# Mamba block and gated MLP on one core: two steps of the projection stage's schedule exchanged, one on SyncE's store queue and one on VectorE

## The chip, the cores and the metric

The kernel runs on one core of one Trainium2 chip. The core has a matrix engine (TensorE, PE in the profile), three engines for elementwise work (VectorE = DVE, ScalarE = ACT, GpSimd = POOL), and a queue engine (SyncE, SP) that here issues nearly all DMA transfers. Each engine takes its instructions strictly in the order in which they are written; semaphores join the engines. The metric is device time of one execution in microseconds (us).

## The reference, cut to what matters

The input x is 4 sequences of 2048 tokens with 256 channels. Two residual branches are added to it; the first is a Mamba block, the second a gated MLP.

```python
xz = layernorm(layernorm(x)) @ W_in          # 512 + 512 columns: xi and z
u = silu(causal_conv4(xi) + conv_b)          # 4 taps along time, per channel
dt_r, Bm, Cm = split(u @ W_xproj)            # 16, 64 and 64 columns
delta = softplus(dt_r @ W_dt + b_dt)
h[t] = h[t-1] * exp(delta[t] * A) + (delta[t] * u[t]) * Bm[t]     # the scan, 2048 steps
y[t] = h[t] . Cm[t] + u[t] * D
x = x + residual + (y * silu(z)) @ W_out
x = x + mlp(layernorm(x))                    # silu(x @ Wg) * (x @ Wu) @ Wd
```

## The kernel before, in words

The program runs four stages one after the other, with a barrier between them: normalisation, projection, scan and output. The change touches only the projection stage. That stage walks over 16 tiles of 512 tokens (four per sequence). For each tile it computes u, silu(z), delta, delta*u, B and C and writes them to DRAM, from where the scan stage reads them later. Since the scan multiplies on TensorE in bf16, delta, delta*u and B are each split into three bf16 parts whose sum is the float32 value: part 0 is a cast, part 1 a cast of what is left, part 2 what is left after that. Delta goes out as it lies (tile `dparts`, eight stores into `scratch_delta_rows`, one for each product of parts). The parts of delta*u and of B (`uparts`, `b_parts`) are first transposed by TensorE into PSUM and copied by ScalarE into `u_turn` and `b_turn`, which go out as eight stores into `scratch_u_rows` and one into `scratch_b_rows`.

The order in which every engine does this is written out by hand in one `step(i, c, b, ahead1, ahead2)` for each engine: i is the tile, c its place in its sequence, b the sequence, `ahead1` the tile i + 1 and `ahead2` the tile i + 2 (None past the last tile). Front work runs ahead of back work. What each engine does in step i:

- TensorE: `front(i+1)` (the W_in products, `p_in`), `back(i)` (the W_xproj and W_dt products, `p_bk`), `turn(i)`. Turn(i) transposes the parts that step i - 1 made, so the stage ends with an extra `turn(16)`.
- ScalarE: `front(i+1)` (four copies into `xi`, L530, and four silu into `sz`), then `dtr`, `b_in` and `c_out` from the back products, `middle(i+1)` (u = silu of the convolution, L542), the four `v` of tile i, Abs and Exp, then Ln, then `take_turns(i)` (L577 and L583), which copies what turn(i) has left in PSUM. There is one `u_turn` and one `b_turn`: `take_turns(i)` begins with `act.wait_ge(turns_stored, i * 144 + 144)`, which is met when the nine stores of `turn_stores(i - 1)` have landed.
- VectorE: `softplus(i)` (four passes over 128x2048), a cast of B (called b1 below, L655), `split(i)` (six passes: first delta, then delta*u), a cast of the rest of B, and `front(i+2)`: the four-tap convolution of tile i + 2, 4 multiplies (L607) and 12 multiply-adds (L610) of 128x512, and a copy of the last three columns for the next tile (L615). The convolution waits for ScalarE's `xi` copies of tile i + 2, which are in ScalarE's step i + 1, straight behind `take_turns(i)`.
- GpSimd: `du` (delta*u) once softplus is done, the rest of B behind b1, `dparts[:, 2]` (it signals `d3_done`), `uparts[:, 2]`, `b_parts[:, 2]`.
- SyncE: the stores, in three groups. `front_stores(i+1)`: `sz` and `u`. `turn_stores(i)`: waits for `take_turns(i)`, then nine stores. `back_stores(i)`: waits for `d3_done` of tile i, then eight stores of `dparts` and one of C.

All stores of the stage stand in SyncE's one queue. The buffers `dparts`, `sz`, `u_turn` and `b_turn` exist once, `u` and `c_out` twice.

Of the kernel before, what the change touches and what calls it, by code (L numbers as in the profile page):

```python
# [36 lines left out]
TW = 512  # L37
# [275 lines left out]
def project_stage(nc, d, xnT):  # L313

    with ExitStack() as ctx:
# [21 lines left out]
        c_out = sb("p_c_out", [P, 2, TW])  # L337
# [65 lines left out]
        @block.sync  # L403
        def _(sp):
            wx = d["W_xproj"].rearrange("(m p) n -> p m n", p=P)
            sp.dma_start(w_in[:, :, :], d["W_in"].rearrange("(k p) n -> p k n", p=P)).then_inc(weights, 16)
            sp.dma_start(w_x[:, :, 0:RANK], wx[:, :, 0:RANK]).then_inc(weights, 16)
            for r in range(4):
                at, frm = RANK + NS * r, RANK + NS * (r // 2)
                sp.dma_start(w_x[:, :, at:at + NS], wx[:, :, frm:frm + NS]).then_inc(weights, 16)  # L410
            sp.dma_start(w_dt[:, :], d["W_dt"]).then_inc(weights, 16)
            sp.dma_start(conv_w[:, :, :], d["conv_w"].rearrange("(m p) o k -> p m (o k)", p=P)).then_inc(weights, 16)
            sp.dma_start(conv_b[:, :], d["conv_b"].rearrange("(m p) -> p m", p=P),
                         allow_slow_non_contiguous=True).then_inc(weights, 16)
            sp.dma_start(b_dt[:, :], d["b_dt"].rearrange("(m p) -> p m", p=P),
                         allow_slow_non_contiguous=True).then_inc(weights, 16)

            def tile_of(dram, i):
                return dram.rearrange("(m p) t -> p m t", p=P)[:, :, bass.ds(i * TW, TW)]

            def front_stores(i, c, b):
                sp.wait_ge(in_read, i * 8 + 10)
                sp.dma_start(tile_of(d["sz"], i), sz[:, :, :]).then_inc(sz_stored, 16)
                sp.wait_ge(u_ready, i * 4 + 8)
                sp.dma_start(tile_of(d["u"], i), u[:, c % 2]).then_inc(u_stored[c % 2], 16)

            def back_stores(i, c, b):
                sp.wait_ge(d3_done, i + 2)
                for k, (_, j) in reversed(list(enumerate(COMBOS))):
                    sp.dma_start(tile_of(d["delta_rows"][k], i), dparts[:, j]).then_inc(dparts_stored, 16)  # L430
                sp.dma_start(d["C"][:, bass.ds(i * TW, TW)], c_out[:, c % 2, :]).then_inc(c_stored[c % 2], 16)

            def turn_stores(i):

                rows = bass.ds(i * TW, TW)
                sp.wait_ge(turn_read, i * 11 + 22)
                for k, (_, j) in enumerate(COMBOS):
                    sp.dma_start(d["u_rows"][rows, k, :].rearrange("(s p) q -> p s q", p=P),
                                 u_turn[:, j, :, :]).then_inc(turns_stored, 16)
                sp.dma_start(d["b_rows"][rows].rearrange("(s p) c n -> p s c n", p=P),  # L440
                             b_turn[:, :, :, :]).then_inc(turns_stored, 16)

            def step(i, c, b, ahead1, ahead2):
                if ahead1:
                    front_stores(*ahead1)
                turn_stores(i)
                back_stores(i, c, b)

            front_stores(0, 0, 0)
            over_tiles(sp, step)  # L450
            turn_stores(NT)
            for s in range(2):
                sp.wait_ge(u_stored[s], 16 * (NT // 2 + 1))
                sp.wait_ge(c_stored[s], 16 * (NT // 2 + 1))
            sp.wait_ge(sz_stored, 16 * (NT + 1))
            sp.wait_ge(dparts_stored, 16 * NCB * (NT + 1))
            sp.wait_ge(turns_stored, 144 * (NT + 2))
# [133 lines left out]
        @block.vector  # L591
        def _(dve):
            dve.sem_inc(delta_done, 1)
            nc.vector.memset(uparts[:, :, :, :], 0.0).then_inc(cleared, 1)
            nc.vector.memset(b_parts[:, :, :], 0.0).then_inc(cleared, 1)
            nc.vector.memset(xi[:, :, 0:TAPS - 1], 0.0).then_inc(xi_free, 1)
            dve.wait_ge(weights, 16 * n_weights)

            def front(i, c, b):
                dve.wait_ge(xi_free, i + 1)  # L600
                for k in range(TAPS):
                    for m in range(MI):
                        tap, wk = xi[:, m, k:k + TW], conv_w[:, m, k:k + 1]
                        if k == 0:
                            dve.wait_ge(in_read, i * 8 + 3 + m)
                            dve.wait_ge(u_ready, i * 4 + m + 1)
                            nc.vector.tensor_scalar(acc[:, m, :], tap, wk, None, ALU.mult).then_inc(conv_step, 1)  # L607
                        else:
                            dve.wait_ge(conv_step, i * 12 + (k - 1) * 4 + m + 1)
                            nc.vector.scalar_tensor_tensor(  # L610
                                out=acc[:, m, :], in0=tap, scalar=wk, in1=acc[:, m, :], op0=ALU.mult,
                                op1=ALU.add).then_inc(conv_step if k < TAPS - 1 else conv_done, 1)
                dve.wait_ge(conv_done, i * 4 + 4)
                if c + 1 < TPB:
                    nc.vector.tensor_copy(xi[:, :, 0:TAPS - 1], xi[:, :, TW:TW + TAPS - 1]).then_inc(xi_free, 1)  # L615
                else:
                    nc.vector.memset(xi[:, :, 0:TAPS - 1], 0.0).then_inc(xi_free, 1)

            def softplus(i):

                dve.wait_ge(exp_done, i + 1)
                dve.wait_ge(d3_done, i + 1)
                nc.vector.tensor_scalar(w1[:, :, :], ex[:, :, :], 1.0, None, ALU.add).then_inc(w1_done, 1)
                dve.wait_ge(w1_done, i + 1)
                nc.vector.scalar_tensor_tensor(out=ex[:, :, :], in0=w1[:, :, :], scalar=1.0, in1=ex[:, :, :],
                                               op0=ALU.subtract, op1=ALU.subtract).then_inc(tail_done, 1)
                dve.wait_ge(tail_done, i + 1)
                dve.wait_ge(ln_done, i + 1)
                nc.vector.tensor_tensor(lw[:, :, :], lw[:, :, :], ex[:, :, :], ALU.subtract).then_inc(log_done, 1)
                dve.wait_ge(log_done, i + 1)  # L630
                nc.vector.scalar_tensor_tensor(out=lw[:, :, :], in0=v[:, :, :], scalar=0.0, in1=lw[:, :, :],  # L631
                                               op0=ALU.max, op1=ALU.add).then_inc(delta_done, 1)

            def split(i):
                for src, rest, parts, free, first, whole, one, left, two in (
                        (lw, w1, dparts, (dparts_stored, i * (16 * NCB) + 16 * NCB), delta_done, i + 2, d1_done, dr_done,
                         d2_done),
                        (du, du_rest, uparts, (turned, i * 8 + 8), du_done, i + 3, u1_done, ur_done, u2_done)):
                    dve.wait_ge(first, whole)
                    dve.wait_ge(*free)  # L640
                    nc.vector.tensor_copy(parts[:, 0], src[:, :, :]).then_inc(one, 1)
                    dve.wait_ge(one, i + 1)
                    if rest is du_rest:
                        dve.wait_ge(u3_done, i + 1)
                    nc.vector.tensor_tensor(rest[:, :, :], src[:, :, :], parts[:, 0], ALU.subtract).then_inc(left, 1)
                    dve.wait_ge(left, i + 1)
                    nc.vector.tensor_copy(parts[:, 1], rest[:, :, :]).then_inc(two, 1)

            def step(i, c, b, ahead1, ahead2):

                softplus(i)
                dve.wait_ge(back_read, i * 7 + 9)
                dve.wait_ge(turned, i * 8 + 8)
                dve.wait_ge(b3_done, i + 1)
                nc.vector.tensor_copy(b_parts[:, 0], b_in[:, :]).then_inc(b1_done, 1)  # L655
                split(i)
                dve.wait_ge(br_done, i + 2)
                nc.vector.tensor_copy(b_parts[:, 1], b_rest[:, :]).then_inc(b2_done, 1)
                if ahead2:
                    front(*ahead2)  # L660

            front(0, 0, 0)
            front(1, 1, 0)
            over_tiles(dve, step)
# [640 lines left out]
```

## Time and profile before

| | |
|---|---|
| median of 3 runs | 6525.91 us (6525.4 to 6528.38) |
| profiled execution | 6525.4 us, span 6523.6 us |
| normalisation stage | about 0 to 163 us |
| projection stage | about 163 to 1042.5 us |
| scan stage, then output stage | from 1042.5 us to the end |
| busy over the span | PE 92%, DVE 86%, ACT 51%, POOL 32% |

The shares of busy time are those of the scan stage, which takes most of the span; in the projection stage they are lower on every engine. A timeline row gives the start, the duration, the engine, the source line, the operation with the tile written and the tile read, the count, and in brackets how long the engine had been idle before it and what released it. SPq rows are DMA issues; how long the transfer takes to land is given by the DMA view.

### The profile page before, as it was taken

The numbers are of one execution on the slowest core, as the hardware profiler recorded it, in microseconds if no ns is written. First come the engines' busy times: TensorE is split into PE (matmuls) and PEld (weight loads), VectorE is DVE, ScalarE is ACT, GpSimd is POOL, SyncE is SP. The second block draws the span as 40 slices with busy tenths as digits, with TensorE's granted clock in tenths as the row PEclk, the third lists the DMA queues.
The fourth block names the chain that finished last, engine by engine and source line by source line (L and its number), as shares of the span: only waits on it lengthen the run. The fifth ranks groups of instructions, "written<-read, shape, count | busy, mean of one in ns | idle before, by whom it ended". The sixth has DMA issues, their size and how long they took to land. (4 is left out here: it accounts for less than half of the span.)

```text
span 6523.6 us, 156332 instructions
## 1 busy us (share of the span) xinstructions
PE 5986.6 (92%) x46272; PEld 3512.2 (54%) x46304; DVE 5611.1 (86%) x3489; ACT 3336.9 (51%) x7459; POOL 2102.1 (32%) x6848
## 2 busy tenths in 40 slices
PE   2777774999999999999999999999999999988998
PEld 1333332555555555555555555555555555546666
DVE  8677775999999999999999999999999999974443
ACT  1555553555555555555555555555555555541111
POOL 4233334333333333333333333333333333320000
PEclk9878776999999999999999999999999999999999
DMA  4466664111111111111111111111111111123331
GB/s 146 165 208 215 217 219 141 36 37 37 34 37 36 36 38 34 38 36 35 38 34 39 36 35 38 35 38 37 35 37 35 37 37 34 37 55 121 106 103 61
DMA packets 1133185, 452.03 MB, mean 69 GB/s; under 512 B 762608, under 2 KB 1088944, under 8 KB 1132736
## 3 DMA queue, kind: packets, MB, share of 16 engines
q1 hardware_dynamic: 1121456, 438.77, 25.4%
q10 hardware_dynamic: 11664, 12.52, 0.5%
q8 instruction: 26, 0.43, 0.0%
q14 instruction: 39, 0.32, 0.0%
HBM read 229.72 MB, written 221.77 MB: 69 GB/s over the span
## 5 line engine op out<-in xcount | busy, mean ns | idle before, releaser
L917 DVE TENSOR_TENSOR_SCAN s_h<-s_decay,s_ubank 128x1024 f32<-128x1024 f32 x2048 | 4572.2, 2274 | 206.0 <-ACT s_ubank L891 137.5
L876 ACT ACTIVATE s_decay<-s_abank 128x512 f32<-128x512 f32 x4096 | 2223.3, 596 | 1443.2 <-PE s_abank L827 1438.8
L849 PE MATMUL s_ubank<-s_x,s_w 128*128 128x128 bf16 x16384 | 2123.6, 309 | 0.1
L812 PE MATMUL s_ybank<-s_h,s_window 128*16 128x256 f32 x16448 | 1953.7, 603 | 1.8 <-DVE s_h L917 1.8
L849 PEld LDWEIGHTS s_ubank<-s_x,s_w 128*128 128x128 bf16 x16384 | 1715.5, 129 | 73.9 <-DVE s_h L917 0.4
L827 PE MATMUL s_abank<-s_x,s_a 128*128 128x256 bf16 x8192 | 1339.8, 280 | 55.5 <-DMA s_w<-scratch_b_rows 55.5
L952 POOL TENSOR_TENSOR s_carry<-s_decay,s_h 128x32 f32<-128x32 f32 x2016 | 592.4, 294 | 2297.4 <-ACT s_decay L876 2252.3
L827 PEld LDWEIGHTS s_abank<-s_x,s_a 128*128 128x128 bf16 x8192 | 708.0, 108 | 902.7 <-issue 708.9
L812 PEld LDWEIGHTS s_ybank<-s_h,s_window 128*16 128x16 f32 x16448 | 408.5, 104 | 819.9 <-issue 817.2
L957 POOL TENSOR_TENSOR s_seed<-s_carry,s_first 128x32 f32<-128x32 f32 x2048 | 518.0, 253 | 699.5 <-ACT s_first L885 558.9
L959 POOL TENSOR_TENSOR s_decay<-s_none 128x32 f32<-128x32 f32 x2048 | 510.3, 249 | 0.3
L891 ACT ACTIVATE s_ubank<-s_seed 128x32 f32<-128x32 f32 x2048 | 415.2, 203 | 136.5 <-PE s_ubank L849 2.1
L885 ACT ACTIVATE s_first<-s_firstbank 128x256 f32<-128x256 f32 x256 | 98.6, 385 | 450.6 <-PE s_firstbank L838 450.6
L1131 PE MATMUL o_gu<-o_xparts,o_wgu 128*128 128x512 bf16 x1120 | 250.8, 379 | 24.0 <-DVE o_hid L1234 22.2
L1175 ACT ACTIVATE o_sg<-o_gu 128x512 f32<-128x512 f32 x96 | 57.4, 598 | 410.1 <-PE o_gu L1131 407.9
L497 PE MATMUL p_turn<-p_ident,p_uparts 128*128 128x128 bf16 x816 | 97.2, 309 | 160.6 <-ACT p_u_turn L577 128.1
L467 PE MATMUL p_in<-xnT,p_w_in 128*128 (+1 forms) x512 | 227.4, 601 | 16.0 <-DMA p_b_dt<-in_b_dt 12.7
L681 POOL TENSOR_TENSOR p_du<-p_lw,p_u 128x2048 f32<-128x2048 f32 x16 | 72.2, 4512 | 474.8 <-DVE p_lw L631 474.8
L1131 PEld LDWEIGHTS o_gu<-o_xparts,o_wgu 128*128 128x128 bf16 x1152 | 111.1, 98 | 159.0 <-DVE o_hid L1234 33.0
L497 PEld LDWEIGHTS p_turn<-p_ident,p_uparts 128*128 128x128 bf16 x816 | 79.3, 141 | 197.7 <-ACT p_u_turn L577 137.0
L1141 PE MATMUL o_ob<-o_wd,o_hid 128*128 128x256 f32 x768 | 170.0, 381 | 10.6 <-DVE o_hid L1234 10.6
L482 PE MATMUL p_bk<-p_dtr,p_w_dt 16*128 16x512 f32 x128 | 88.9, 828 | 94.8 <-ACT p_v L561 94.8
(121 smaller groups left out, 3224.2 us busy)
## 6 DMA issues: line engine op xcount, KB each, us to landing
scratch_u_rows<-p_u_turn SPq DMA_DIRECT2D x136, 512.0 KB, 5.7
scratch_delta_rows<-p_dparts SPq DMA_DIRECT2D x128, 512.0 KB, 6.2
s_x<-scratch_delta_rows SPq DMA_DIRECT2D x1024, 64.0 KB, 3.5
s_x<-scratch_u_rows SPq DMA_DIRECT2D x2048, 32.0 KB, 1.7
scratch_y<-s_y SPq DMA_DIRECT2D x1036, 16.0 KB, 1.4
scratch_sz<-p_sz SPq DMA_DIRECT2D x16, 1024.0 KB, 7.2
scratch_u<-p_u SPq DMA_DIRECT2D x16, 1024.0 KB, 4.1
s_w<-scratch_b_rows SPq DMA_DIRECT2D x256, 64.0 KB, 2.4
```

Source lines behind the costliest of these rows:

```text
L467: last = nc.tensor.matmul(in_bank[:, m % 2, :], w_in[:, k, m * P:(m + 1) * P], xnT[:, k, bass.ds(i * TW, TW)], start=(k == 0), stop=(k == ...
L497: last = nc.tensor.transpose(turn_bank[:, g % 2, n * P:(n + 1) * P], src, ident[:, :])
L812: last = nc.tensor.matmul(y_bank[32 * ct:32 * ct + WIN, 0:PAIRS], window[:, s, t * WIN:(t + 1) * WIN], H[s][:, :, t], start=(tt == 0), sto ...
L827: last = nc.tensor.matmul(a_bank[:, b, jj], a_w[:, half, j, :], x1[:, g, :, half, j, s * T:(s + 1) * T], start=True, stop=True)
L849: last = nc.tensor.matmul(dst.rearrange("p q t -> p t q"), w2[:, g, 4 * s + e, :], x2[:, s, :, e, q:q + 16], start=True, stop=True)
L876: nc.scalar.activation(decay[:, k % RING, 16 * b:16 * b + 16, :], a_bank[:, b].rearrange("p j r t -> p (j r) t"), ACT.Exp).then_inc(exp_do ...
L891: nc.scalar.activation(u_bank[:, k % 2, :, 0], seed[:, k % CPS, :], ACT.Identity).then_inc(seeded, 1)
L917: nc.vector.tensor_tensor_scan(H[s][:, PT * k:PT * k + PT, :].rearrange("p q t -> p (q t)"), decay[:, k % RING].rearrange("p q t -> p (q t)"),
L952: nc.gpsimd.tensor_tensor(carry[:, k % CPS, :], decay[:, k % RING, :, 0], before, ALU.mult).then_inc(carried, 1)
L957: nc.gpsimd.tensor_tensor(seed[:, k % CPS, :], carry[:, k % CPS, :], first[:, s, PT * k:PT * k + PT], ALU.add).then_inc(carried, 1)
L959: nc.gpsimd.tensor_tensor(decay[:, k % RING, :, 0], none[:, :], none[:, :], ALU.mult).then_inc(carried, 1)
L1131: last = nc.tensor.matmul(gu[:, m % 2, r, :], wgu[:, r, kk, m * P:(m + 1) * P], xparts[:, part, kk, :], start=(n == 0), stop=(n == 3 * KD ...
```

## The change

Two moves, with no instruction added. On SyncE, `back_stores(i)` is now issued ahead of `turn_stores(i)`; within `back_stores`, C goes first and the eight delta stores run forward through the list of products, not backward. On VectorE, the convolution of tile i + 2 now stands straight behind `softplus(i)`, ahead of b1 and `split(i)`.

```diff
             def back_stores(i, c, b):
                 sp.wait_ge(d3_done, i + 2)
-                for k, (_, j) in reversed(list(enumerate(COMBOS))):
+                sp.dma_start(d["C"][:, bass.ds(i * TW, TW)], c_out[:, c % 2, :]).then_inc(c_stored[c % 2], 16)
+                for k, (_, j) in enumerate(COMBOS):
                     sp.dma_start(tile_of(d["delta_rows"][k], i), dparts[:, j]).then_inc(dparts_stored, 16)
-                sp.dma_start(d["C"][:, bass.ds(i * TW, TW)], c_out[:, c % 2, :]).then_inc(c_stored[c % 2], 16)
...
             def step(i, c, b, ahead1, ahead2):
                 if ahead1:
                     front_stores(*ahead1)
+                back_stores(i, c, b)
                 turn_stores(i)
-                back_stores(i, c, b)
...
             def step(i, c, b, ahead1, ahead2):
 
                 softplus(i)
+                if ahead2:
+                    front(*ahead2)
                 dve.wait_ge(back_read, i * 7 + 9)
                 dve.wait_ge(turned, i * 8 + 8)
                 dve.wait_ge(b3_done, i + 1)
@@
                 split(i)
                 dve.wait_ge(br_done, i + 2)
                 nc.vector.tensor_copy(b_parts[:, 1], b_rest[:, :]).then_inc(b2_done, 1)
-                if ahead2:
-                    front(*ahead2)
```

On SyncE, in the kernel before, the last turn stores of a step (`scratch_u_rows`, `scratch_b_rows`) stand ahead of the first delta store:

```order
L438 DMA scratch_u_rows<-p_u_turn 128x4x512
L440 ISA
L440 DMA scratch_b_rows<-p_b_turn 128x4x512
L428 REGISTER_ALU
L430 ISA
L430 DMA scratch_delta_rows<-p_dparts 128x4x512
```

In the changed kernel the store of u is followed by C and the delta stores of the same step:

```order
L424 ISA
L425 DMA scratch_u<-p_u 128x4x512
L428 REGISTER_ALU
L429 ISA
L429 DMA scratch_C<-p_c_out 128x512
L431 REGISTER_ALU
L431 DMA scratch_delta_rows<-p_dparts 128x4x512
```

and the turn stores come behind the eighth delta store:

```order
L431 DMA scratch_delta_rows<-p_dparts 128x4x512
L436 ISA
L438 ISA
L438 DMA scratch_u_rows<-p_u_turn 128x4x512
L438 ISA
```

So the wait for `d3_done` now stands ahead of all nine turn stores. On VectorE, in the kernel before, the last pass of softplus (L631) is followed by b1 (L655), the split of delta and of delta*u, the second cast of B (L658) and only then the convolution (L607):

```order
L631 SCALAR_TENSOR_TENSOR p_lw<-p_v,p_lw 128x2048
L652 ISA
L653 ISA
L655 CAST p_b_parts<-p_b_in 128x512
L639 REGISTER_ALU
L640 ISA
L641 CAST p_dparts<-p_lw 128x2048
L645 TENSOR_TENSOR p_w<-p_lw,p_dparts 128x2048
L647 CAST p_dparts<-p_w 128x2048
```

In the changed kernel the convolution begins behind softplus:

```order
L631 SCALAR_TENSOR_TENSOR p_lw<-p_v,p_lw 128x2048
L600 REGISTER_ALU
L605 ISA
L606 ISA
L607 TENSOR_SCALAR p_acc<-p_xi,p_conv_w 128x512
```

and b1 (now L657) and the split stand behind its last multiply-add and its copy:

```order
L610 SCALAR_TENSOR_TENSOR p_acc<-p_xi,p_conv_w,p_acc 128x512
L615 COPY p_xi<-p_xi 128x4x3
L654 ISA
L655 ISA
L657 CAST p_b_parts<-p_b_in 128x512
L640 ISA
L641 CAST p_dparts<-p_lw 128x2048
```

The convolution's 17 instructions have passed b1, the six passes of the split and the second cast of B.

## Rows read from the trace of the kernel before

**Rows 1.** Busy time in two stretches of the projection stage: start:end and length, engines, clock, DMA.
```profile
217.00:955.80 738.80, 520.88 (x1736) 239.29 (x1736) 558.51 (x407) 410.84 (x507) 238.55 (x70) 0.78 0.63 214
955.80:1042.50 86.70, 32.40 (x196) 19.12 (x196) 50.39 (x23) 36.45 (x46) 34.64 (x10) 0.64 0.80 266
```

**Rows 2.** Timeline of ACT, first copies of `take_turns` for steps 0, 14, 15, 16.
```profile
217.04 1.92 ACT L577 ACTIVATE p_u_turn<-p_turn 128x1024 bf16<-128x1024 bf16 x2
...
955.88 1.92 ACT L577 ACTIVATE p_u_turn<-p_turn 128x1024 bf16<-128x1024 bf16 x2
...
987.44 1.94 ACT L577 ACTIVATE p_u_turn<-p_turn 128x1024 bf16<-128x1024 bf16 x2 [0.28 <-PE p_turn L497]
...
1018.46 1.94 ACT L577 ACTIVATE p_u_turn<-p_turn 128x1024 bf16<-128x1024 bf16 x2 [22.75 <-PE p_turn L497]
```

**Rows 3.** Timeline of DVE in one tile.
```profile
741.68 1.23 DVE L623 TENSOR_SCALAR p_w<-p_ex 128x2048 f32<-128x2048 f32 x1 [10.95 <-ACT p_ex L566]
...
751.49 3.27 DVE L655 CAST p_b_parts<-p_b_in 128x512 bf16<-128x512 f32 x1 [1.61 <-PE p_turn L497]
754.68 1.21 DVE L641 CAST p_dparts<-p_lw 128x2048 bf16<-128x2048 f32 x1
...
768.71 0.42 DVE L658 CAST p_b_parts<-p_b_rest 128x512 bf16<-128x512 f32 x1
769.04 6.38 DVE L607 TENSOR_SCALAR p_acc<-p_xi,p_conv_w 128x512 f32<-128x512 f32 x4
```

**Rows 4.** Timeline of ACT around the same tile.
```profile
728.64 2.71 ACT L542 ACTIVATE p_u<-p_acc,p_conv_b 128x512 f32<-128x512 f32 x4 [4.85 <-DVE p_acc L610]
...
744.78 1.92 ACT L577 ACTIVATE p_u_turn<-p_turn 128x1024 bf16<-128x1024 bf16 x2
...
750.89 2.14 ACT L583 ACTIVATE p_b_turn<-p_turn 128x512 bf16<-128x512 bf16 x5
...
758.46 0.60 ACT L530 ACTIVATE p_xi<-p_in 128x512 f32<-128x512 f32 x1 [1.12 <-PE p_in L467]
```

**Rows 5.** Timeline of SP's DMA issues in the same tile.
```profile
753.20 8.92 SPq L438 DMA_DIRECT2D scratch_u_rows<-p_u_turn  x8
...
762.31 1.22 SPq L440 DMA_DIRECT2D scratch_b_rows<-p_b_turn  x1
...
765.54 10.11 SPq L430 DMA_DIRECT2D scratch_delta_rows<-p_dparts  x8
```

**Rows 6.** A quiet convolution (second stage's first tile), ACT's last `xi` copy and DVE's closing copy.
```profile
168.25 0.60 ACT L530 ACTIVATE p_xi<-p_in 128x512 f32<-128x512 f32 x1 [1.12 <-PE p_in L467]
...
177.35 0.17 DVE L615 COPY p_xi<-p_xi 128x12 f32<-128x12 f32 x1
```

**Rows 7.** DMA view of one tile, 700 to 752.7: count, KB each, median us from issue to landing.
```profile
scratch_u_rows<-p_u_turn SPq DMA_DIRECT2D x8, 512.0 KB, 5.5
scratch_delta_rows<-p_dparts SPq DMA_DIRECT2D x8, 512.0 KB, 6.3
...
scratch_b_rows<-p_b_turn SPq DMA_DIRECT2D x1, 512.0 KB, 6.3
scratch_C<-p_c_out SPq DMA_DIRECT2D x1, 256.0 KB, 6.2
```

**Rows 8.** Timeline of SP, the last turn stores of the stage.
```profile
1026.76 8.94 SPq L438 DMA_DIRECT2D scratch_u_rows<-p_u_turn  x8
1035.74 1.34 SPq L440 DMA_DIRECT2D scratch_b_rows<-p_b_turn  x1
```

**Rows 9.** Two stretches with the DMA engines full (last columns: DMA share, GB/s).
```profile
703.00:729.00 26.00, 22.07 (x51) 8.26 (x49) 25.86 (x21) 7.02 (x11) 11.60 (x4) 0.94 1.03 342
778.00:784.00 6.00, 0.00 (x0) 0.00 (x0) 5.54 (x10) 2.58 (x4) 0.00 (x0) 0.70 1.00 354
```

**Rows 10.** Granted clock (third column from the end) late in two rounds of transposes.
```profile
750.00:751.30 1.30, 0.86 (x13) 0.69 (x13) 0.00 (x0) 1.30 (x3) 1.30 (x1) 1.00 0.00 0
...
1022.70:1024.50 1.80, 1.21 (x17) 0.86 (x16) 0.00 (x0) 1.73 (x2) 0.00 (x0) 0.98 0.53 184
```

## The prediction, made before the changed kernel was run

> **What bounds the kernel now.** I read the busy shares by stretch first, then the timeline of one tile on each engine, then the DMA view. The change touches only the projection stage, so the scan, where PE is 92% busy over the span, says nothing about it. In the stage's steady part DVE is busy for 558.5 of 738.8 us, PE for 520.9, ACT for 410.8, and the DMA engines are busy at 0.63 [rows 1]. No engine is full, so a circle of waits sets the pace. Its length is read from the first copies of `take_turns`: from step 0 to step 14 they lie 955.88 - 217.04 = 738.84 us apart, 14 periods of 52.77 us. The two last periods, which have no convolution, are 987.44 - 955.88 = 31.56 and 1018.46 - 987.44 = 31.02 us [rows 2].
>
> The circle shows in one tile. DVE is idle only 10.95 us ahead of softplus, waiting for ACT's Exp [rows 3], and ACT is idle 4.85 us ahead of u, waiting for DVE's convolution [rows 4]. So: softplus, split and convolution on DVE, then u, v, Abs and Exp on ACT, then softplus again. The stores are beside it. The nine turn stores are issued from 753.20 and the last, at 762.31 [rows 5], lands 6.3 us later [rows 7], at 768.6. The next `take_turns` needs them a period after 744.78 [rows 4], at 797.55. The slack is 29 us. The delta stores follow at 765.54 [rows 5], so SyncE meets its two groups in the order in which they become ready.
>
> **The change, the convolution's move.** It gives something: b1 is a 128x512 cast that takes 3.27 us while GpSimd works on du and 0.42 us when GpSimd is quiet; the four multiplies take 6.38 us while GpSimd works [rows 3]. In the new place GpSimd has little to do, and ACT no longer waits for the convolution. ACT's 4.85 us of idle time ahead of u [rows 4] would go, and what would be late next is C's copy, which waits for PE. By itself the circle would shrink to about 52.77 - 4.85 = 47.9 us. It costs something too: the convolution needs the `xi` copies, the last of which starts 758.46 - 744.78 = 13.68 us after `take_turns` begins [rows 4], and b1 and the split now stand behind it. Before, b1 followed the transposes at 751.49, 6.71 us after 744.78 [rows 3, 4]. So `d3_done` comes later.
>
> **The change, the stores' move.** The wait for `d3_done` now stands ahead of the turn stores, which have been ready since `take_turns` ended at 753.03 [rows 4]. Behind them, in turn, waits the next `take_turns`, since `u_turn` exists once. This closes a new circle: `take_turns`, `xi`, convolution, b1, split of delta, GpSimd's third part, C and eight delta stores, nine turn stores, landing, `take_turns`. Its length:
>
> - from the first copy of `take_turns` to the start of the last `xi` copy: 13.68 us [rows 4];
> - from there to the end of the convolution and its closing copy, with GpSimd quiet: 177.52 - 168.25 = 9.27 us [rows 6]. GpSimd's work for the step before is over by then, since in this circle the engines stand still for some 15 us before `take_turns` may begin (62.6 us less the 47.9 that they need);
> - b1, alone: 0.42 us and a gap of some 0.03 [rows 3];
> - from the end of b1 at 754.76 [rows 3] to the first delta issue at 765.54 [rows 5]: 10.78 us, for two casts and a subtraction on DVE and GpSimd's pass. All of it runs as before;
> - the stores. C is 256 KB, eight delta stores and nine turn stores are 512 KB each [rows 7], so 0.262 + 17 x 0.524 = 9.17 MB. With the DMA engines full they move 342 GB/s [rows 9]: 26.8 us. The fixed part is taken from the last turn stores, which met an idle queue: issued from 1026.76, the last at 1035.74 [rows 8], landed by 6.3 us more [rows 7], 15.28 us for 4.72 MB, of which 13.80 are transfer at 342 GB/s. That leaves 1.48 us. Together 28.3 us. Issue doesn't limit this: eight delta issues take 10.11 us and nine turn issues 10.3 [rows 5], less than the transfer;
> - ScalarE's start on the semaphore: about 0.1 us, an estimate from such gaps.
>
> The sum is 13.68 + 9.27 + 0.45 + 10.78 + 28.3 + 0.1 = 62.6 us, 9.8 us over the old period. It is longer than the 47.9 us of the engines' circle, so it decides, and the 4.85 us are not seen: they become waiting. I bound the stores' term, which the trace shows nowhere in one piece. From below: 354 GB/s, the faster full stretch [rows 9], gives 25.9 us and takes 0.9 off. From above: if the queue runs dry once between the groups, the fixed 1.5 us come twice. I take 28.3, as the 26 us stretch at 342 GB/s has nearly this mixture of stores.
>
> A rule that speaks for a shorter batch: the full stretch moved 342 GB/s [rows 9] and the fixed part was 1.48 us [rows 7, 8]. The Trainium skill, "DMA: Bandwidth & Descriptors", section "Anatomy of one DMA — SWDGE (gpsimd) path", fits a transfer as 2.0 us plus its bytes at 436 GB/s. By that the stores would take 23.0 us, an estimate from that page, and the period would be 57.3 us. The trace speaks against this rate here.
>
> **How many periods.** The start of `take_turns(0)` at 217.04 doesn't depend on the stores. Each of the steps 0 to 13 has a convolution, so 14 periods of 62.6: 14 x 9.8 = 138 us. In steps 14 and 15 there is none, b1 starts 6.71 us after `take_turns`, and the circle is 6.71 + 0.45 + 10.78 + 28.3 + 0.1 = 46.3 us in place of 31.56 and 31.02: 14.7 + 15.3 = 30 us. What follows `take_turns(16)` is as before. The first stage, the scan and the output stage keep their time. In all 168 us: the profiled execution of 6525.4 us becomes 6693 us. It is 0.5 us below the median of the runs shown, which I neglect.
>
> The order of the eight delta stores, and C before them, cost nothing: all land in one batch ahead of the turn stores, and the buffers they free (`dparts`, `c_out`) are wanted half a period later. Should that cover be gone, C's 0.262 MB is 0.8 us.
>
> **The rivals.**
>
> 1. Faster: the turn stores land in time all the same and only the convolution's move counts. Then 14 x 4.85 = 68 us go: 6457 us. For it speaks the old slack of 29 us. Against it: 13.68 + 9.27 + 0.45 + 10.78 = 34.2 us pass before the first store is issued, and of 47.9 us that leaves 13.7. It decides only if 9.17 MB landed in that time, at twice the rate of [rows 9].
> 2. The queue drains faster when 18 stores stand in it at once. At 354 GB/s the result is 6525 + 14 x 8.9 + 28 = 6678 us, within my range. To leave my range it would have to run above 9.17 MB / 25.7 us = 357 GB/s, which neither full stretch reached [rows 9]. By the fit of the Trainium skill (same page and section as above) it would be 14 x 4.5 + 2 x 9.7 = 82 us more than before, some 6608 us, an estimate.
> 3. Slower still: PE idles 15 us more before each `take_turns`, and were its clock still at the lower level (1.2 GHz, a granted clock of 0.5) during the `p_in` products, the last `xi` copy would come some 7 us later (758.46 less 751.3, doubled), in 14 periods 100 us: 6793 us. Against it: late in the transposes the granted clock was back at 1.00 (2.4 GHz) after the usual pause, and at 0.98 after a pause of 22.75 us [rows 2, 10].
>
> **How the numbers follow.** I give the forecast 0.90, rival 1 0.03, rival 2 beyond my range 0.04, rival 3 0.03. The predicted time is 6693 us. The range is 6675 to 6718: below, 354 GB/s (6678) and a little; above, the fixed part paid twice in 16 circles (+24). No change is within 0.2%, 13 us, about what a measurement of this kernel can tell. The gain of rival 1 is beyond that, and hardly a case lies between: faster 0.03, same 0.01, slower 0.96.
>
> **What would show it.** The first copies of `take_turns` should lie 62.6 us apart, and the last two gaps be 46 us. ACT's L577 should be released by a DMA of `scratch_b_rows` or `scratch_u_rows`, after some 15 us of idle time. C should be issued some 34 us after `take_turns` begins, and b1 and the four multiplies take 0.4 and under 0.6 us each. The projection stage ends near 1210 us, not 1042.5, and the scan is as long as before. Wrong would be: a period of 48 us with ACT never held by a DMA (rival 1); the DMA engines above 360 GB/s over the batch (rival 2); `xi` copies more than 1.72 us apart (rival 3).

## The result, and the profile after

The changed kernel takes 6700.26 us (median of 4 runs, 6699.3 to 6700.79) against 6527.15 us of the kernel before in the same set of runs: a ratio of 1.0265, interval 1.0247 to 1.0283, or 173 us more. The forecast was 6693 us, range 6675 to 6718.

The profiled execution took 6696.66 us (span 6694.9). The whole loss lies in the projection stage. It now ends at 1216.0 us, where it ended at 1042.5; the scan's groups of lines are as long as before. The stage's steady part answers to [rows 1] (start:end and length, PE, weight loads, DVE, ACT, POOL, clock, DMA share, GB/s):

```profile
216.50:1099.00 882.50, 515.61 (x1736) 236.67 (x1736) 464.30 (x409) 408.18 (x507) 240.07 (x71) 0.73 0.52 177
1099.00:1216.30 117.30, 35.10 (x196) 20.47 (x196) 37.49 (x21) 36.55 (x45) 29.41 (x10) 0.57 0.64 213
```

VectorE is busy for 464 us where [rows 1] have 558.5: the convolution and b1 no longer run beside GpSimd. That is 94 us of VectorE's time saved and 144 us of the stage's time lost in the same 14 periods. The work has become cheaper, the waiting dearer.

The waits of ScalarE and of the store queue in the changed kernel, the first over the whole stage, the second between 320 and 1000 us (who waited for whom: us in total, times, longest):

```profile
ACT p_u_turn L577 <- DMA scratch_b_rows<-p_b_turn: 268.7, 16, 38.1
```
```profile
SPq L429 <- POOL p_dparts L685: 379.3, 10, 39.8
```

Sixteen times, once for each `take_turns` from 1 to 16, ScalarE stands still until the last turn store has landed. In the kernel before it never does: the idle time ahead of these copies is none, or ends with PE ([rows 2] show four of the 17). And SyncE itself waits 38 us in each step for GpSimd's third part of delta. Behind that wait stand the nine turn stores, which in the period shown below are ready for the last 26 us of it (from 793.86 to 819.80).

One period of the changed kernel, first ScalarE's timeline, then VectorE's, then SyncE's; these answer to [rows 4], [rows 3] and [rows 5]:

```profile
785.59 1.94 ACT L577 ACTIVATE p_u_turn<-p_turn 128x1024 bf16<-128x1024 bf16 x2 [15.14 <-DMA scratch_b_rows<-p_b_turn]
...
799.28 0.60 ACT L530 ACTIVATE p_xi<-p_in 128x512 f32<-128x512 f32 x1 [1.12 <-PE p_in L467]
...
817.24 2.54 ACT L542 ACTIVATE p_u<-p_acc,p_conv_b 128x512 f32<-128x512 f32 x4
...
848.30 1.94 ACT L577 ACTIVATE p_u_turn<-p_turn 128x1024 bf16<-128x1024 bf16 x2 [16.30 <-DMA scratch_b_rows<-p_b_turn]
```
```profile
800.00 0.49 DVE L607 TENSOR_SCALAR p_acc<-p_xi,p_conv_w 128x512 f32<-128x512 f32 x1 [1.23 <-ACT p_xi L530]
800.40 8.03 DVE L610 SCALAR_TENSOR_TENSOR p_acc<-p_xi,p_conv_w,p_acc 128x512 f32<-128x512 f32 x12
808.50 0.07 DVE L617 MEMSET p_xi<- 128x12 f32 x1
808.74 0.43 DVE L657 CAST p_b_parts<-p_b_in 128x512 bf16<-128x512 f32 x1 [0.17 <-issue]
...
828.80 1.23 DVE L623 TENSOR_SCALAR p_w<-p_ex 128x2048 f32<-128x2048 f32 x1 [5.28 <-ACT p_ex L566]
```
```profile
819.80 0.34 SPq L429 DMA_DIRECT2D scratch_C<-p_c_out  x1
820.32 9.06 SPq L431 DMA_DIRECT2D scratch_delta_rows<-p_dparts  x8
829.65 10.97 SPq L438 DMA_DIRECT2D scratch_u_rows<-p_u_turn  x8
840.79 1.20 SPq L440 DMA_DIRECT2D scratch_b_rows<-p_b_turn  x1
```

The row to look at is the first: 15.14 us of idle time that end with a DMA. From it the circle can be walked. The last `xi` copy starts 13.69 us after it; the convolution runs alone and its closing step (a memset here, as a new sequence begins) ends at 808.57, 9.29 us on; b1 ends at 809.17; C is issued at 819.80; the last turn store is issued at 840.79 and lands 7.5 us later, at 848.3, where the next `take_turns` begins. The stores' part over most of its length, in the same columns as above:

```profile
820.00:847.00 27.00, 4.36 (x20) 2.28 (x20) 11.59 (x7) 10.60 (x9) 9.78 (x3) 0.53 1.00 331
821.00:847.00 26.00, 3.77 (x20) 1.97 (x18) 10.59 (x7) 9.67 (x7) 9.78 (x3) 0.51 1.03 339
```

The DMA engines are full and PE is all but idle. The first stretch takes in the start of the batch, when the queue had just been given its first store; from 821 on the stores move 339 GB/s.

### The profile page after: what moved, and what is told of

Read it like the earlier page. It is cut to its first block and busy times, and to the rows that moved or that the text cites. A ratio compares the mean times of both kernels' runs of the same rounds, so it can differ in the third digit from the quotient of the medians.

```text
span 6694.9 us, 156361 instructions
## 1 busy us (share of the span) xinstructions
PE 5983.9 (89%) x46304; PEld 3510.4 (52%) x46304; DVE 5502.8 (82%) x3489; ACT 3327.8 (50%) x7459; POOL 2090.2 (31%) x6848
## 5 line engine op out<-in xcount | busy, mean ns | idle before, releaser
L607 DVE TENSOR_SCALAR p_acc<-p_xi,p_conv_w 128x512 f32<-128x512 f32 x64 | 31.4, 491 | 335.8 <-ACT p_xi L530 335.8
L467 PE MATMUL p_in<-xnT,p_w_in 128*128 (+1 forms) x512 | 229.7, 606 | 15.7 <-DMA p_b_dt<-in_b_dt 12.6
L577 ACT ACTIVATE p_u_turn<-p_turn 128x1024 bf16<-128x1024 bf16 x102 | 98.8, 1021 | 275.9 <-DMA scratch_b_rows<-p_b_turn 268.7
```

What stands on the lines that cost most here:

```text
L467: last = nc.tensor.matmul(in_bank[:, m % 2, :], w_in[:, k, m * P:(m + 1) * P], xnT[:, k, bass.ds(i * TW, TW)], start=(k == 0), stop=(k == ...
```

## The experiments

Each was timed in three rounds beside the kernel before, which stood at 6525.6 us in the first set (e1 to e4) and 6525.2 us in the second (e5 to e7). The changed kernel's time comes from the set above, in which the kernel before stood at 6527.2 us; differences against it, and between e4 and e7, are of runs from different sets. The distances between the first copies of `take_turns`, read from ScalarE's timeline of each kernel (mean of the 14 periods of the steps 0 to 13, then the two last):

| kernel | us | ratio, 95% interval | mean of 14 | step 14 | step 15 |
|---|---|---|---|---|---|
| before | 6525.6 | | 52.77 | 31.56 | 31.02 |
| changed | 6700.3 | 1.0247 to 1.0283 | 63.04 | 46.24 | 46.66 |
| e1, convolution's move only | 6456.8 | 0.9878 to 0.9911 | 47.82 | 31.56 | 31.02 |
| e2, stores' move only | 6557.2 | 1.0031 to 1.0065 | 52.77 | 49.02 | 46.66 |
| e3, delta stored twice | 6896.5 | 1.0551 to 1.0586 | 75.32 | 58.84 | 58.77 |
| e4, e1 with u early | 6421.0 | 0.9823 to 0.9855 | 45.47 | 32.06 | 31.03 |
| e5, changed, old order within | 6697.9 | 1.0249 to 1.0283 | 63.01 | 46.29 | 46.37 |
| e6, changed, delta split first | 6490.7 | 0.9931 to 0.9965 | 47.89 | 47.66 | 46.45 |
| e7, e4 with B's parts early | 6427.0 | 0.9835 to 0.9868 | 45.98 | 32.27 | 30.48 |

The theory was that of the prediction: a circle of the engines' own and a circle through the stores, the longer of which sets the period; and the second becomes long only where both moves come together. The main rivals were that one of the moves is costly by itself, or both by halves.

**e1: the convolution's move alone.** SyncE's code as before the change:

```diff
             def step(i, c, b, ahead1, ahead2):        # SyncE
                 if ahead1:
                     front_stores(*ahead1)
-                back_stores(i, c, b)
                 turn_stores(i)
+                back_stores(i, c, b)
```

> The convolution stands behind softplus as in the changed kernel; SyncE's queue is as before the change. Theory (two circles: one of the engines, one through the stores; only both moves together close the second): the turn stores are issued when take_turns ends and land some 23.6 us after it began, so ScalarE is never held by a DMA; the engines' circle sets the pace at 52.77 - 4.85 = 47.9 us, 14 periods, and the last two are 31.5 us: 14 x 4.85 = 68 us less than before, 6459 us (6450 to 6475). Rival A (the convolution's wait for the xi copies is itself what costs): slower than before, since split follows it; d3_done comes 16.7 us later in each period. Rival B (both moves cost by themselves, about half each): some 6610 us.

Measured 6456.8 us, a ratio of 0.9894: 69 us faster than before. `take_turns` is not held by any DMA in the stage, and two tiles run as follows (ACT):

```profile
602.59 1.92 ACT L577 ACTIVATE p_u_turn<-p_turn 128x1024 bf16<-128x1024 bf16 x2
...
634.21 2.54 ACT L542 ACTIVATE p_u<-p_acc,p_conv_b 128x512 f32<-128x512 f32 x4
...
650.18 1.92 ACT L577 ACTIVATE p_u_turn<-p_turn 128x1024 bf16<-128x1024 bf16 x2
```

No idle time in brackets ahead of u, where [rows 4] have 4.85 us behind DVE: ScalarE goes from C's copy straight to u. Rival A falls: the convolution's new place is the good half of the change.

**e2: the stores' move alone.** VectorE's code as before the change:

```diff
                 softplus(i)
-                if ahead2:
-                    front(*ahead2)
                 dve.wait_ge(back_read, i * 7 + 9)
...
                 nc.vector.tensor_copy(b_parts[:, 1], b_rest[:, :]).then_inc(b2_done, 1)
+                if ahead2:
+                    front(*ahead2)
```

> Only SyncE's order is changed (back stores ahead of turn stores, C first, products forward); VectorE is as before the change. Theory: the circle through the stores is 20.8 us to the first store plus 28.4 us of stores = 49.2 us, which is under the engines' 52.77 us, so the steps with a convolution keep 52.8 us and ScalarE isn't held there; in steps 14 and 15, which have none, 49.2 us take the place of 31.56 and 31.02: +36 us in all, 6563 us (6555 to 6572). Rival B (each move costs about half by itself): some 6610 us. Rival C (the stores' move is free): 6527 us.

Measured 6557.2 us, 32 us over the kernel before (ratio 1.0048). The 14 periods have to 0.01 us the mean of before, though the stores are now issued in the new order; only the two last, without a convolution, grow. In the period of 641.33 the last turn store is issued at 683.19 and lands 7.4 us later, at 690.6, 3.5 us ahead of the next `take_turns`: of the 29 us of slack that is what the stores' move leaves. The waits over the stage say the same, two holds in place of sixteen:

```profile
ACT p_u_turn L577 <- DMA scratch_b_rows<-p_b_turn: 55.8, 2, 38.1
```

So -69 and +32 us alone, and +173 together (6700.3 against 6527.2): the moves don't add. One detail was off: I gave 49.2 us to both last periods, and the second is 46.66. By then `take_turns(15)` had been held, so du was over before b1, which ran alone and not beside GpSimd.

**e3: more bytes in the batch.** The changed kernel with each delta store issued a second time, into another tensor (the semaphore's counts doubled to match):

```diff
                 for k, (_, j) in enumerate(COMBOS):
                     sp.dma_start(tile_of(d["delta_rows"][k], i), dparts[:, j]).then_inc(dparts_stored, 16)
+                for k, (_, j) in enumerate(COMBOS):
+                    sp.dma_start(tile_of(d["delta_again"][k], i), dparts[:, j]).then_inc(dparts_stored, 16)
```

> The changed kernel with each of the eight delta stores of a tile issued a second time into another scratch tensor that nobody reads (8 x 0.524 = 4.19 MB more in each step, ahead of the turn stores). Theory: the transfer is in the circle with its full length, at 331 to 342 GB/s 12.3 to 12.7 us for each of the 16 steps: +197 to +203 us over the changed kernel, about 6900 us; the periods 75.3 to 75.7 us, the last two 58.8. Rival (issue or a fixed time for each store bounds, not the bytes): at 1.2 us an issue +9.6 us a step, +154 us, 6854 us. Rival (the stores are not in the circle): no change from 6700.

Measured 6896.5 us, 196 us over the changed kernel (198 when each is set against the kernel before in its own set). The mean period grew by 12.3 us and the two last by 12.6 and 12.1, for 4.19 MB, which is 333 to 346 GB/s. The store queue and the row of the whole batch in this kernel:

```profile
857.08 0.34 SPq L429 DMA_DIRECT2D scratch_C<-p_c_out  x1
857.61 9.07 SPq L431 DMA_DIRECT2D scratch_delta_rows<-p_dparts  x8
866.78 11.18 SPq L433 DMA_DIRECT2D scratch_delta_again<-p_dparts  x8
```
```profile
857.00:896.00 39.00, 5.66 (x20) 2.79 (x20) 11.74 (x7) 10.75 (x9) 9.78 (x3) 0.50 1.00 331
```

From 858 to 896 alone it is 339 GB/s, as in the changed kernel. The bytes are in the circle with their full length, and the rival by which the number of issues decides (6854 us) falls. ScalarE is now held for 27.51 us in that period:

```profile
897.95 1.94 ACT L579 ACTIVATE p_u_turn<-p_turn 128x1024 bf16<-128x1024 bf16 x2 [27.51 <-DMA scratch_b_rows<-p_b_turn]
```

**e5: the order within the group.**

```diff
                 sp.wait_ge(d3_done, i + 2)
-                sp.dma_start(d["C"][:, bass.ds(i * TW, TW)], c_out[:, c % 2, :]).then_inc(c_stored[c % 2], 16)
-                for k, (_, j) in enumerate(COMBOS):
+                for k, (_, j) in reversed(list(enumerate(COMBOS))):
                     sp.dma_start(tile_of(d["delta_rows"][k], i), dparts[:, j]).then_inc(dparts_stored, 16)
+                sp.dma_start(d["C"][:, bass.ds(i * TW, TW)], c_out[:, c % 2, :]).then_inc(c_stored[c % 2], 16)
```

> The changed kernel with the eight delta stores backward again and C behind them, the group still ahead of the turn stores. Theory: all nine land in one batch ahead of the turn stores, so their order in it is worth nothing: 6700 us (6692 to 6708), periods of 63 us. Rival: C first costs, as its buffer or the start of the batch matters: 0.8 us in each of 16 steps, 6687 us.

Measured 6697.9 us with a mean period of 63.01 us, against 6700.3 and 63.04. The two were timed in different sets and their intervals (1.0249 to 1.0283 and 1.0247 to 1.0283) lie on each other, so no difference is shown. Of the three edits on SyncE only the exchange of the groups counts.

**e6: what stands ahead of `d3_done`.** The changed kernel with b1 and the delta half of the split put back ahead of the convolution; `split` takes a slice of its two halves:

```diff
                 softplus(i)
-                if ahead2:
-                    front(*ahead2)
                 dve.wait_ge(back_read, i * 7 + 9)
...
                 nc.vector.tensor_copy(b_parts[:, 0], b_in[:, :]).then_inc(b1_done, 1)
-                split(i)
+                split(i, slice(0, 1))
+                if ahead2:
+                    front(*ahead2)
+                split(i, slice(1, 2))
```

> The changed kernel, stores in the new order, with b1 and the delta half of the split put back ahead of the convolution; only the delta*u half stays behind it. Theory: what costs is the convolution standing ahead of d3_done in the circle through the stores. b1 is back at 6.7 us after take_turns began, that circle is 46.3 to 49.2 us (b1 beside du or not), about the engines' 47.9: periods of 48 to 49.5 us in place of 63, the last two 46.3 and 46.7: 6480 to 6515 us, faster than before though SyncE's order is the slow one. Rival (the stores' new order costs whatever stands ahead of d3_done): near 6700.

Measured 6490.7 us, ratio 0.9948: 210 us faster than the changed kernel (207 us faster than e5, of the same set), with SyncE's new order kept, and 34 us faster than the kernel before. VectorE and SyncE in one tile:

```profile
608.72 3.10 DVE L655 CAST p_b_parts<-p_b_in 128x512 bf16<-128x512 f32 x1 [1.77 <-PE p_turn L497]
...
617.29 5.49 DVE L607 TENSOR_SCALAR p_acc<-p_xi,p_conv_w 128x512 f32<-128x512 f32 x4
```
```profile
621.86 0.34 SPq L429 DMA_DIRECT2D scratch_C<-p_c_out  x1
```

C is issued at 621.86, which is 20.0 us after `take_turns` began at 601.84; in the changed kernel it was 819.80 - 785.59 = 34.2 us. Those 14 us are what the convolution's move put into the circle; with them gone, the nine back stores ahead of the turn stores fit in. They only just do: the next `take_turns` begins at 650.33, 28.47 us after C, the same stores' part as in the changed kernel, and ScalarE is still held for 0.3 to 1.9 us ahead of 11 of the 14. So here the two circles are about equally long.

```profile
650.33 1.94 ACT L577 ACTIVATE p_u_turn<-p_turn 128x1024 bf16<-128x1024 bf16 x2 [0.66 <-DMA scratch_b_rows<-p_b_turn]
```

The two last periods were 47.66 and 46.45 us, the first 1.4 over the 46.3 that I had given. The stage pays a little for the old place of b1 and the first casts: the four multiplies stand beside GpSimd again and take 5.49 us, which the engines' circle has time for.

**e4: a version that takes the gain further.** As e1, and ScalarE takes u between dtr and B's copy:

```diff
                 nc.scalar.activation(dtr[:, :], bk_bank[0:RANK, 2, :], ACT.Identity).then_inc(back_read, 1)
+                if ahead1:
+                    middle(*ahead1)
                 act.wait_ge(back_ready, i * 7 + 2)
...
                 nc.scalar.activation(c_out[:, c % 2, :], bk_bank[:, 1, :], ACT.Identity).then_inc(back_read, 1)
-                if ahead1:
-                    middle(*ahead1)
                 act.wait_ge(delta_done, i + 1)
```

> As e1, and ScalarE takes the silu of the convolution (u of the next tile) between dtr and b_in, not behind C's copy. Theory: with the convolution early, the engines' circle runs over TensorE's back products, C's copy, u, v, Abs, Exp; u (2.5 us) comes off it, as its convolution is done 22.7 us after take_turns began and dtr is copied 24.1 us after it. Period 47.9 - 2.5 = 45.4 us, 14 x 7.4 = 103 us under the kernel before: 6424 us (6415 to 6445). Next is late TensorE's turn, which waits for GpSimd's b_parts 43.2 us after take_turns began. Rival: that wait, or the delta stores, already sets the pace in e1, and e4 equals e1.

Measured 6421.0 us, ratio 0.9839: 105 us faster than the kernel before and the fastest of all here. The period is 45.47 us. What is late next is what was expected, TensorE's transposes behind GpSimd (PE's timeline):

```profile
626.73 1.89 PE L497 MATMUL p_turn<-p_ident,p_uparts 128*128 128x128 bf16 x16 [8.48 <-POOL p_b_parts L689]
```

**e7: an attempt at that wait.**

```diff
                         (du, du_rest, uparts, (turned, i * 8 + 8), du_done, i + 3, u1_done, ur_done, u2_done)):
+                    if rest is du_rest:
+                        dve.wait_ge(br_done, i + 2)
+                        nc.vector.tensor_copy(b_parts[:, 1], b_rest[:, :]).then_inc(b2_done, 1)
...
                 split(i)
-                dve.wait_ge(br_done, i + 2)
-                nc.vector.tensor_copy(b_parts[:, 1], b_rest[:, :]).then_inc(b2_done, 1)
...
+                pool.wait_ge(b2_done, i + 1)
+                nc.gpsimd.tensor_tensor(b_parts[:, 2], b_rest[:, :], b_parts[:, 1], ALU.subtract).then_inc(b3_done, 1)
                 pool.wait_ge(d2_done, i + 1)
```

> As e4, and the second cast of B goes ahead of the delta*u half of the split on VectorE, its third part ahead of dparts[:, 2] on GpSimd. Theory: in e4 TensorE's turn waits for b_parts and take_turns starts 3.7 us after Exp ended, in e1 it was 3.1; with b_parts 2.1 us earlier take_turns starts as in e1: 14 x 0.6 = 8 us under e4, 6413 us (6406 to 6420). Rival: d3_done, now 1.5 us later, or uparts holds it: as e4 or slower, 6421 to 6430.

A miss: 6427.0 us, 6 us more than e4 and not 8 less. The intervals of the two ratios (0.9835 to 0.9868 and 0.9823 to 0.9855) overlap, so that it is slower rests on the periods, 45.98 against 45.47 us in one profiled execution of each. VectorE and GpSimd in one tile:

```profile
613.71 3.12 DVE L648 TENSOR_TENSOR p_du_rest<-p_du,p_uparts 128x2048 f32<-128x2048 f32 x1
616.86 4.97 DVE L650 CAST p_uparts<-p_du_rest 128x2048 bf16<-128x2048 f32 x1
624.73 2.33 DVE L623 TENSOR_SCALAR p_w<-p_ex 128x2048 f32<-128x2048 f32 x1 [2.90 <-ACT p_ex L566]
```
```profile
612.62 2.07 POOL L686 TENSOR_TENSOR p_b_parts<-p_b_rest,p_b_parts 128x512 bf16<-128x512 f32 x1 [3.82 <-DVE p_b_parts L641]
614.64 6.10 POOL L688 TENSOR_TENSOR p_dparts<-p_w,p_dparts 128x2048 bf16<-128x2048 f32 x1
621.91 4.07 POOL L690 TENSOR_TENSOR p_uparts<-p_du_rest,p_uparts 128x2048 bf16<-128x2048 f32 x1 [1.16 <-DVE p_uparts L650]
```

B's last part did leave the path, but GpSimd's pass over dparts moved with it and now lies beside the cast L650, which takes 4.97 us, not 1.23. So uparts comes late, and its pass, until 625.98, lies beside the first pass of softplus, L623, which takes 2.33 us in place of 1.23 [rows 3]. Ln waits for that pass, and the period grows to 45.98 us. This account is read from one tile, and no further run tests it. I had moved GpSimd's work by its own length and not asked which VectorE passes it would then stand beside.

## Why the prediction was right, point by point

- **The bound before.** A circle of the engines with 29 us of slack in the stores. e2 shows that slack at work: the turn stores start later in every step and none of the 14 periods moves.
- **The convolution's move by itself**: -4.85 us a period worked out, 52.77 - 47.82 = 4.95 measured in e1.
- **The new circle**: it was to be 62.6 us long. In the period shown, against the terms: to the last `xi` copy 13.69 (13.68), convolution 9.29 (9.27), b1 with its gap 0.60 (0.45), to the first store 10.63 (10.78), stores up to the next `take_turns` 28.5 (28.3 and 0.1). Sum 62.7 us.
- **The mean of the 14** is 63.04 us, 0.4 over the forecast, and 14 x 0.4 = 6 us is most of the 7 by which 6700 lies over 6693. The term that was too small is the first. From the first copy of `take_turns` to the start of the last `xi` copy, for which the prediction had 13.68 us, it was 13.66 to 14.23 us in 13 of the 14 periods and 15.93 in one, which lasted 65.02 us: 14.01 in the mean. The stores' part, from C's issue to the next `take_turns`, hardly varied (28.45 to 28.63 us). What moved the `xi` copies was TensorE's granted clock. Two periods, that of 404.90 (65.02 us) and that of 785.59 (62.71 us), each with PE's first transposes behind `take_turns` and then the clock (third column from the end) from the start of the `p_in` products to the first `xi` copy:

```profile
405.98 1.95 PE L497 MATMUL p_turn<-p_ident,p_uparts 128*128 128x128 bf16 x16 [18.70 <-ACT p_u_turn L577]
411.80:415.60 3.80, 3.80 (x6) 1.73 (x6) 0.00 (x0) 2.97 (x6) 0.00 (x0) 0.50 0.00 0
```
```profile
786.67 1.95 PE L497 MATMUL p_turn<-p_ident,p_uparts 128*128 128x128 bf16 x16 [18.84 <-ACT p_u_turn L577]
792.10:794.10 2.00, 2.00 (x9) 1.04 (x7) 0.00 (x0) 1.76 (x5) 0.00 (x0) 1.00 0.00 0
```

PE had been idle for nearly the same time, 18.70 and 18.84 us. In the second period it had its higher level back (2.4 GHz, 1.00) when the products began; in the first they began at the lower one (1.2 GHz, 0.50), and the first `xi` copy came 10.72 us after `take_turns` and not 8.54. Five other periods have a granted clock of 0.72 to 0.93 between 6.3 and 8.5 us after `take_turns` began, and their last `xi` copies start after 13.78 to 14.23 us. Seven have 0.99 or 1.00 there and 13.66 to 13.70 us. The last, of 659.13, has 1.00 and 14.07 us: a table load of ScalarE (1.28 us) stands ahead of its first `xi` copy. The periods of e5 divide in the same way.
- **The stores' part** was right in its rate too: 339 GB/s once the queue was full, against the 342 taken from [rows 9]. 9.17 MB at 339 GB/s and the 1.48 us are 28.5 us, as measured.
- **The two last periods**: 46.3 us forecast, 46.24 and 46.66 measured.
- **The order within the group** costs nothing that e5 could show.
- **The other rate.** The Trainium skill, "DMA: Bandwidth & Descriptors", section "Anatomy of one DMA — SWDGE (gpsimd) path", fits the time of a transfer issued from GpSimd as 2.0 us plus its bytes at 436 GB/s. By that rate e3 would have added 4.19 MB / 436 GB/s = 9.6 us a step, an estimate from that page; its stores, issued from SyncE, added 12.3. The measurement decides, and it stands with [rows 9]. No run here issues the stores from GpSimd.
- **The rivals.** Rival 1 (faster, 6457 us) describes e1 (6456.8 us), in which the turn stores keep their place, and not the change. Rival 2 fell with e3. Rival 3 fell in its size: for it the lower clock had to last through the `p_in` products in all 14 periods, and even in the period of 404.90 the granted clock was 1.00 from 415.6 on, with the later `xi` copies 1.72 us apart. But its mechanism is there in small. The prediction took from [rows 10] that the clock is back before these products begin; in six of the 14 periods it came back later than in the rest, which cost 2.2 us once and 0.1 to 0.6 us in the others, some 4 us in all. That this would stay so small could not be read from [rows 10].

## What to carry to other kernels

In a queue that is served in order, a wait belongs behind everything that is ready earlier. Here two moves, worth -69 us and +32 us alone, made +173 us together, because one made a producer late and the other put nine ready stores, whose buffer exists once, behind that producer. When a change touches two queues, walk the circle that leads through both (buffer free, work, late producer, stores, landing, buffer free), add it up from rows, and compare it with the circle that sets the pace now; slack that hides each move alone can be used up only once.

## What the runs showed of the hardware

- A queue kept full moved 339 GB/s in the changed kernel (26 us) and in e3 (38 us), with stores of 1 KB rows and a DMA engines' share of 1.03. The time from issue to landing of the B rows was 6.3 us in the kernel before [rows 7], where eight stores are issued just ahead of them, and 7.5 us in the changed kernel, where 17 are.
- After a pause of TensorE of the same length the granted clock did not always come back at the same time: after 18.70 us it was still 0.50 in the first 3.8 us of the `p_in` products, after 18.84 us it was 1.00 when they began. A forecast that takes the clock from one such pause can be off by these 2.2 us.
- What GpSimd's work costs VectorE depends on which pass it lies beside. The same cast of 128x2048 took 1.23 us alone and 4.97 us beside GpSimd's pass over dparts (e7). The subtraction of 128x2048 ahead of it, which takes 6.04 us beside that pass in the changed kernel, took 3.12 us in e7. Both passes of e7 end a little after a pass of GpSimd does: the subtraction 2.1 us after the one over b_parts (614.69), the cast 1.1 us after the one over dparts (620.74). In e6, with GpSimd quiet, they take 2.29 and 1.23 us, so it looks as if they had hardly moved on before; these are single instances. e7's loss is this exchange, seen in one tile.
